# Ten transformer phases on eight cores: who rounds the first weights, and when the rounding DMAs start

## The diff under test

ScalarE now rounds all eight chunks of the first self phase, the last three inside the loop over head pairs (pairs 0, 1 and 2). The six whole loads that stood behind split chunk 9 go one by one behind chunks 11 to 16. GpSimd makes 14 chunks by the end of phase 0 and 21 by the end of phase 1 (13 and 22 before), so it makes 11 and then 7 of them itself behind the three of VectorE (10 and then 9 before). Rounding DMAs may be issued up to two chunks ahead over the end of a phase, unless the slot is freed by the phase's last chunk.

```diff
-WHOLE_AFTER = {9: 6, 20: 1, 22: 2, 23: 1, 25: 1, 26: 3, 31: 4, 39: 3, 40: 1, 44: 3, 48: 3}
+WHOLE_AFTER = {11: 1, 12: 1, 13: 1, 14: 1, 15: 1, 16: 1, 20: 1, 22: 2, 23: 1, 25: 1, 26: 3, 31: 4, 39: 3, 40: 1, 44: 3, 48: 3}
...
-BY_SCALAR = SPLIT[0:5]
-SPLIT_BY = [13, 22, 26, 36, 40, 45, 48, 54, 54, 54]
+BY_SCALAR = SPLIT[0:8]
+SPLIT_BY = [14, 21, 26, 36, 40, 45, 48, 54, 54, 54]
...
+def phase_making(n):
+    return next(g for g in range(len(PHASES)) if n < SPLIT_BY[g])
...
+def may_cast(n, g):
...
+    last = STREAM[SPLIT[n - NSLOT]] if n >= NSLOT else (-1, "")
+    return phase_making(n) <= g or last[0] < g or (last[0] == g and last[1] not in ("O1", "D1"))
...
+def cast_limit(n):
...
+    limit = n + 1
+    while limit < min(n + 3, len(SPLIT)) and may_cast(limit, phase_making(n)):
+        limit += 1
+    return limit
...
+def casts_behind(i):
+    n = NTH[i]
+    done = max([cast_limit(m) for m in range(len(BY_SCALAR), n)], default=len(BY_SCALAR) + 2)
+    return SPLIT[done:max(cast_limit(n), done)]
...
             act_o_high(act, s, r, p)
+            if g == 0 and 5 + p < len(BY_SCALAR):
+                act_split(act, BY_SCALAR[5 + p])
...
             if i not in BY_SCALAR:
-                for later in (chunks[n:n + 3] if n == 0 else chunks[n + 2:n + 3]):
+                for later in casts_behind(i):
                     high_load(later)
...
             if i in BY_SCALAR:
-                high_load(chunks[n + 2])
+                if NTH[i] + 2 >= len(BY_SCALAR):
+                    high_load(SPLIT[NTH[i] + 2])
```

More of the change, by code:

```diff
@@ L1346, in pool_bias, with pool_stream @@
             .then_inc(xb_done, 1)
-    def pool_stream(pool, chunks, between):
+    def pool_stream(pool, g, chunks, between):
         def high_load(i):
@@ L1431, in _ @@
                     pool_rsqrt(pool, g)
-                pool_stream(pool, [i for i in BY_POOL if streamed <= NTH[i] < SPLIT_BY[g]], lambda: pool_between(pool, g))
+                pool_stream(pool, g, [i for i in BY_POOL if streamed <= NTH[i] < SPLIT_BY[g]], lambda: pool_between(pool, g))
                 streamed = SPLIT_BY[g]
```

## The computation

```python
def layer_norm(x, g, b):
    mu = jnp.mean(x, axis=-1, keepdims=True)
    var = jnp.var(x, axis=-1, keepdims=True)
    return (x - mu) * jax.lax.rsqrt(var + EPS) * g + b
...
# 16 heads of 64; ctx has 77 rows of 192
x = attention(layer_norm(x), layer_norm(x), wq1, wk1, wv1, wo1, bo1) + x   # "self"
x = attention(layer_norm(x), ctx, wq2, wk2, wv2, wo2, bo2) + x             # "cross"
h, gate = split(layer_norm(x) @ w_up + b_up)                               # "ff", 256 to 2 x 1024
x = (h * gelu(gate)) @ w_down + b_down + x
```

## Where the time went without the edit

| | before |
|---|---|
| time, median of 3 runs | 379.63 us (378.21 to 388.72) |
| profiled execution, its time | 381.08 us |
| its span on the slowest core (2) | 379.3 us |
| spans of all cores | 372.3 to 379.3 us |
| granted TensorE clock, mean of core 2 | 0.978 (0.978 to 0.991 over the cores) |
| busy PE / DVE / ACT / POOL | 361.0 / 243.0 / 202.4 / 167.4 us |
| rounding DMAs issued by POOL | 49 of 512 KB |
| whole loads by SyncE | 28, six of them in a row behind split chunk 9 |

### Profiler output for the unedited kernel

The page is one execution under the profiler, slowest core; times in us unless marked ns, Lnnn a source line. Parts: engine busy times, 40 slices in busy tenths (PEclk is TensorE's granted clock), DMA queues, the critical chain, the costliest instruction groups (busy, mean ns, idle before and its releaser), DMA issues.

```text
span 379.3 us, 7763 instructions; the slowest of 8 cores (372.3 to 379.3 us)
## 1 busy us (share of the span) xinstructions
PE 361.0 (95%) x2760; PEld 312.9 (83%) x2760; DVE 243.0 (64%) x555; ACT 202.4 (53%) x689; POOL 167.4 (44%) x129
## 2 busy tenths in 40 slices
PE   7999999999589999999999999999999999899996
PEld 5878887997589987888888799879778886787896
DVE  4889985476425447999556655335669996576543
ACT  3956681674234436766377544451546774474442
POOL 1464178595627487419312655927112464200200
PEclk9999999699959999999999999999999999999999
DMA  7899938689999479946383199797131330000000
GB/s 195 278 308 265 284 124 322 203 289 323 327 308 264 161 184 300 318 156 220 126 283 137 56 255 298 240 277 242 52 111 58 112 111 2 14 3 1 2 2 28
DMA packets 20920, 68.63 MB, mean 181 GB/s; under 512 B 2834, under 2 KB 4754, under 8 KB 20882
## 3 DMA queue, kind: packets, MB, share of 16 engines
q1 hardware_dynamic: 12672, 41.40, 37.6%
q0 software_dynamic: 7056, 25.69, 20.0%
q10 hardware_dynamic: 1154, 1.05, 1.4%
HBM read 42.18 MB, written 0.26 MB: 112 GB/s over the span
## 4 chain that ended last, share of the span: by engine, by line
PE 62%; DMA 14%; issue 8%; POOL 7%; DVE 5%; ACT 3%; SPq 0%; DVEq 0%; POOLq 0%; ACTq 0%
DMA W<-stage 11%; PE O_ps L332 5%; POOL W L1371 5%; PE T L448 4%; PE A L278 3%; PE A L279 3%; PE Q L278 3%; PE A L285 3%; PE Q L285 3%; PE Q L279 3%; PE S L433 2%; PE S L556 2%; PE A L752 2%; DMA bias<-bias_in 2%; PE M L312 2%
## 5 line engine op out<-in xcount | busy, mean ns | idle before, releaser
L1371 POOL TENSOR_TENSOR W<-stage,W 128x1024 fp32r<-128x1024 f32 x51 | 121.2, 2383 | 37.8 <-DMA W<-stage 28.5
L1356 POOL DMA_DIRECT2D W<-stage x49 | 27.8, 569 | 95.2 <-PE A L285 27.8
L278 PE MATMUL Q<-hTh,W 128*128 128x256 f32 x128 | 36.2, 312 | 1.6 <-ACT hTh L812 1.6
L970 ACT ACTIVATE S<-S,negmax 128x77 f32<-128x77 f32 x104 | 31.2, 304 | 12.2 <-DVE negmax L1218 9.9
L279 PE MATMUL Q<-hTh,W 128*128 128x256 f32 x128 | 32.5, 283 | 0.0
L866 ACT ACTIVATE S<-S,negmax 128x256 f32<-128x256 f32 x66 | 29.8, 453 | 5.1 <-DVE negmax L1148 5.1
L1339 POOL TENSOR_TENSOR rstd<-mv,halves 128x2 f32<-128x2 f32 x10 | 7.6, 762 | 54.2 <-DVE mv L1073 54.2
L789 ACT ACTIVATE probT<-T 128x512 f32<-128x512 f32 x24 | 14.4, 598 | 26.8 <-PE T L448 26.8
L789 ACT ACTIVATE oTh<-O_ps 128x256 fp32r<-128x256 f32 (+1 forms) x36 | 15.8, 440 | 23.1 <-PE O_ps L332 20.8
L448 PE MATMUL T<-ident,prob 128*128 128x128 f32 x192 | 27.3, 280 | 0.3
L332 PE MATMUL O_ps<-probT,V 128*64 128x256 f32 x192 | 27.0, 392 | 0.4 <-ACT probT L789 0.3
(11 more groups left out here) (230 smaller groups left out, 1027.3 us busy)
## 6 DMA issues: line engine op xcount, KB each, us to landing
stage<-w_in SPq DMA_DIRECT2D x54, 512.0 KB, 5.7
W<-stage POOLq DMA_DIRECT2D x49, 512.0 KB, 6.5
W<-w_in SPq DMA_DIRECT2D x20, 384.0 KB, 10.7
W<-w_in SPq DMA_DIRECT2D x8, 512.0 KB, 7.6
bias<-bias_in ACTq DMA_DIRECT2D x7, 128.0 KB, 6.7
bias<-bias_in SPq DMA_DIRECT2D x2, 128.0 KB, 6.7
mln<-mln_in SPq DMA_DIRECT2D x2, 128.0 KB, 7.3
out<-X SPq DMA_DIRECT2D x2, 128.0 KB, 1.8
```

What stands on the lines that cost most here:

```text
L278: nc.tensor.matmul(o, lhs[0], rhs[0], start=(n in starts), stop=False, skip_group_check=True)
L970: e = nc.scalar.activation(scores, scores, ACT.Exp, bias=negmax[:, u, i:i + 1], accum_out=sums[:, u, i:i + 1])
L1356: pool.dma_start(high(i), staged(i)).then_inc(high_loaded[n % NSTAGE], 16)
L1371: nc.gpsimd.tensor_tensor(low(i), staged(i), high(i).bitcast(F32), ALU.subtract).then_inc(pool_split, 1)
```

## Measured

Run time went up by 3.0%.

The changed kernel takes 390.11 us (median of 4 runs, 389.64 to 390.75). Its ratio to the kernel before is 1.0296, with a 95% interval of 1.0254 to 1.0338: slower by 3%. All ratios here leave out the runs of the kernel before in which a die was disturbed (388.72 and 391.49 us here, 419.47 us among the experiments), so this one compares with 378.21 and 379.63 us.

The account below looks back on a forecast made before the run. GpSimd, making weight splits and then rstd, was taken to bound the kernel at the first two phase ends. 379.6 - 9.9 (4.9 wait, 5.0 clock) + 0.3 = 370.0 us, 8 times in 10 between 365.5 and 378.0.

Parts of the forecast that it names:

- Starts the next phase's roundings before the phase ends: At phase ends on GpSimd: one of the helps that together exceed the 6.5 us by which rstd was late.
- The other phase ends have little to give: Phase ends other than the first cross phase's: little gain, as TensorE waits for no weights there; nothing in the sum.
- The gain of 4.9 + 5.0 us: End of first cross phase: TensorE's wait due to GpSimd goes (4.9 us), and the low clock around it (5.0 us).
- Removes the 9.79 us behind six whole loads: GpSimd no longer stands 9.79 us behind six whole loads; one of the helps for the late rstd.
- The loss that was named as strongest: A rounding DMA issued ahead waits, holding last split and rstd at phase ends: about 383 us; slower by over 2%: 0.07.
- ScalarE's three more roundings, 0.3 us: ScalarE takes three splits of about 1.1 us each, put where it sat idle 1.09 us; allowed cost 0.3 us.

## Afterwards

### Why the prediction was wrong

**The main cause.** The change made the kernel slower because the roundings that run ahead let GpSimd start a subtraction right behind rstd, at the moment when VectorE scales xhat with that rstd. VectorE's 0.41 us became 3.05 us at the end of the first cross phase and 5.93 us at the end of the first ff phase, TensorE stood idle for 2.37 and 5.25 us, and its granted clock was 0.66 in the 10 and 15 us around and behind these waits. With one wait put in, so that the first subtraction of a phase starts behind the scaling, and all else as changed, the kernel went from 390.11 to 376.61 us, or from 1.030 to 0.985 of the kernel before measured beside it. With the roundings ahead as the only change to the kernel before, it was slower by 1.6% and showed the 5.93 us at the end of the first ff phase on every core, and at the first phase end on six of eight.

The ledger, from GpSimd's rstd times on core 5, changed kernel against the one with the wait: at the end of the first cross phase they are level (101.81 and 101.91 us); one phase on the changed kernel is 5.55 us behind (132.07 and 126.52), another phase on 14.77 (196.75 and 181.98), and one more 14.76 (230.40 and 215.64). Of that the longer scalings are 2.64 and 5.52 us; the other 6.6 us lie in the two phases behind them, where the granted clock was 0.66 in 105 to 115 us and in 135 to 150 us (0.50, the lower level of 1.2 GHz, in 140 to 145 us) against 1.00 in both stretches with the wait.

The Trainium skill, "SBUF — State Buffer", section "Who interferes with whom", says that GpSimd and VectorE share one pair of SBUF ports, that `tensor_scalar` can enter a mode that takes that pair, and that the loser fully blocks for the other's whole instruction. The traces agree with the blocking: both long scalings ended 0.16 us behind a subtraction of GpSimd, and in the six kernels on all cores each of VectorE's 106 scalings and centrings of xhat (the subtraction of the mean) that took over 1 us ended 0.14 to 0.17 us behind one. That it is these ports and nothing else between the two engines, no run here separates; the wait that cured it shows that it is the overlap.

**"Starts the next phase's roundings before the phase ends."** The prediction counted this as a help, part of what would let rstd come in time, without asking what GpSimd would do with the time. This is the step that failed: it cost 14.8 us on core 5, where the whole change was to bring 9.6. The roundings in flight had been what kept GpSimd idle behind rstd, and so out of VectorE's way. On the slowest core before (2), at the first phase end, it issued three roundings in 64.75 to 66.41 us and then waited 4.40 us for the first:

```profile
70.81 2.36 POOL L1371 TENSOR_TENSOR W<-stage,W 128x1024 fp32r<-128x1024 f32 x1 [4.40 <-DMA W<-stage]
```

**"The other phase ends have little to give."** The prediction left the ends other than that of the first cross phase out of its sum. They did have little to give, but much to lose: at the end of the first ff phase TensorE had waited for nothing of weight, and it became the dearest place, 9.2 us of the 14.8. The clue stood in the trace before: VectorE's centring of xhat took 2.28 us from 98.36 us on, against a median of 0.354 us. GpSimd's subtraction beside it ended at 100.49 us, the centring at 100.64:

```profile
98.15 2.34 POOL L1371 TENSOR_TENSOR W<-stage,W 128x1024 fp32r<-128x1024 f32 x1 [1.60 <-DMA W<-stage]
```

The prediction read the 2.28 us as work.

**The gain of 4.9 + 5.0 us.** The prediction expected TensorE's wait of 5.96 us at the end of the first cross phase to go, 4.9 us of it due to GpSimd, and with it the low clock, worth 5.0 us. This mechanism was right: with the wait put in and the load order put back the time is 372.67 us against 381.56 (medians; ratio 0.9746), rstd at that phase end waits for VectorE, and on the slowest core the clock is 1.00 in both stretches that had 0.88 and 0.90. That is 8.9 us of the 9.9 expected, in a kernel that has one edit of the change undone and one wait added, and that it comes so near is in part luck. On core 2, the slowest in both traces, rstd came 1.62 us earlier at the first phase end, which the sum left out; the cross phase then gained 8.08 us (4.9 + 2.0 in the sum) and the ff phase behind it 3.05 us (3.0 in the sum); 3.2 us were lost again later, 2.9 of them between the end of the second cross phase and that of the masked layer, where the granted clock was 0.53 in 210 to 217 us. The sum also counted some time twice: the clock had fallen to 0.71 in 102 to 104 us and 0.50 in 104 to 106 us, while TensorE stood idle in the very wait that the 4.9 us stands for.

**"Removes the 9.79 us behind six whole loads."** The prediction took it for a gain that GpSimd would no longer stand behind these loads. Spreading them out moved that traffic instead of saving it: the DMA share in 25 to 40 us fell from 1.15 to 0.34 on the slowest cores, and the first folded key weights and the first rstd came late (rstd at 67.29 us, against 64.02 before). With the collision out of the way this costs 3.9 us (376.61 against 372.67 us); as long as it was there, putting the order back gained nothing (392.89 us), because the earlier rstd met up to two subtractions and a third collision, of 5.93 us on the slowest core. Nor was the spreading needed against the 9.79 us: with the loads put back and the rest of the change kept, no wait of GpSimd for a stage load in 30 to 62 us was over 3.5 us on any core (with the roundings ahead as the only change to the kernel before, the longest was 9.2 to 11.8 us).

**The loss that was named as strongest.** The prediction feared that a rounding issued ahead would wait for its stage load and hold the last subtraction and rstd. This did occur at the first phase end: the issue at 64.39 us waited 1.58 us for its stage load, with a subtraction and rstd behind it. With the load order put back and the wait put in, the roundings still run ahead, and on the slowest core GpSimd waits 2.14 us for VectorE's statistics before it makes that rstd, so the order of issues by itself holds nothing up there. The loss that came was not among those named.

**ScalarE's three more roundings, 0.3 us.** Nothing to be seen: with the wait put in and the load order put back, VectorE's statistics at the first phase end are done, and its centring begins, at 62.29 us, against 62.26 before (medians of the cores). Neither these roundings nor the new chunk counts were run alone.

### What to carry to other kernels

When work is moved earlier, look at what will run beside the chain that was waiting: a short instruction on the critical path can be stretched by a long one that nobody waits for. An instruction whose duration varies between phases at equal shape (0.35 and 2.28 us here) is a warning to be followed up before the change, and the time to run filler work is behind the critical instruction: here one wait that cost GpSimd 0.06 us was worth 13.5 us. The one wait covers the scaling alone: at the end of the second cross phase the centring still ends behind a subtraction and takes about 1.3 us on every core, in both kernels that have it. And a load that seems to stand in the way may be what keeps the DMA engines busy while nothing else can be sent.

### What the hardware showed that was not expected

VectorE lost although its record starts first. At the end of the first ff phase (changed kernel, core 5) the scaling is recorded from 132.89 us, the subtraction from 133.43; 0.41 us would have fitted in between. A rounding DMA's issue alone, without a subtraction queued behind it, did no harm: at the end of the second self phase the issue at 197.49 us and the scaling at 197.56 overlap, and the scaling took 0.41 us; with the wait put in, the issue at 127.26 us (0.61 us) and the scaling at 127.34 overlap as well, again at 0.41 us. The same section of the Trainium skill's "SBUF — State Buffer" lets whoever issues first have the ports; the recorded starts here do not bear that out, but they may not be the moments at which the ports were asked for. Why VectorE lost stays open.

VectorE also did not get in between two subtractions: the one at 133.43 us ended at 135.78, the next began at 136.31 with only a DMA issue between, and the scaling went on to the end of the second. On all eight cores it took 5.93 us.
